# Attention stage of a graph network kernel: edge projections, dots and sums one unit later than the step that feeds them, later steps two units later

**Profile.** The page is one execution under the profiler, slowest core; times in us unless marked ns, Lnnn a source line. Parts: engine busy times, 40 slices in busy tenths (PEclk is TensorE's granted clock), DMA queues, the critical chain, the costliest instruction groups (busy, mean ns, idle before and its releaser), DMA issues. The chain is left out here.

```text
span 3867.5 us, 89198 instructions
## 1 busy us (share of the span) xinstructions
PE 3141.1 (81%) x19833; PEld 2378.0 (61%) x19833; DVE 3208.9 (83%) x10124; ACT 2567.1 (66%) x5605; POOL 2448.0 (63%) x2399
## 2 busy tenths in 40 slices
PE   0011112999999995999999998999999999999993
PEld 0011111666666664888888886777777777777772
DVE  3877774777777777888888883799999999999997
ACT  0025665566665553888888885477887878878777
POOL 2014444777777773787878785566666666667662
PEclk9999999999999996999999998999999999999996
DMA  2037776777777774888888885567777777777773
GB/s 59 4 109 258 261 260 217 216 231 232 233 233 221 216 219 162 300 300 297 298 298 298 297 298 202 181 210 228 233 229 233 234 227 234 227 232 233 228 231 115
DMA packets 492578, 869.36 MB, mean 225 GB/s; under 512 B 71082, under 2 KB 99256, under 8 KB 492364
## 3 DMA queue, kind: packets, MB, share of 16 engines
q1 hardware_dynamic: 452124, 813.78, 64.5%
q0 software_dynamic: 38752, 53.67, 5.7%
q10 hardware_dynamic: 1600, 0.80, 0.1%
HBM read 584.09 MB, written 309.39 MB: 231 GB/s over the span
## 5 line engine op out<-in xcount | busy, mean ns | idle before, releaser
L1870 POOL DMA_INDIRECT att_rows<-h,att_slot_src x588 | 700.9, 1192 | 217.4 <-issue 145.8
L1110 POOL DMA_INDIRECT conv_rows<-messages,conv_slot_src x588 | 616.7, 1049 | 201.6 <-issue 174.3
L1879 POOL TENSOR_TENSOR att_scaled<-att_n1n,k_g_row 128x512 f32<-128x512 f32 x196 | 250.7, 1279 | 290.8 <-ACT att_n1n L1998 277.2
L795 POOL TENSOR_SCALAR msg_y_out<-msg_x_in,msg_inverse,msg_offset 128x128 f32<-128x128 f32 x196 | 162.6, 842 | 374.9 <-DVE msg_offset L757 374.9
L1197 ACT ACTIVATE conv_own_x<-conv_y_in,k_roots 128x128 f32<-128x128 f32 x784 | 250.3, 390 | 184.6 <-DMA conv_y_in<-messages 183.8
L1998 ACT ACTIVATE att_n1n<-att_n,att_small,att_guess 128x128 f32<-128x128 f32 x784 | 339.6, 484 | 2.5 <-DVE att_small L2173 2.5
L2011 ACT ACTIVATE att_out_sb<-att_n,att_small,att_guess 128x128 f32<-128x128 f32 x784 | 338.7, 486 | 1.2 <-DVE att_small L2173 1.1
L811 PE MATMUL msg_edges<-msg_ones,msg_hot 96*128 96x1 bf16 x588 | 46.9, 172 | 325.5 <-DVE msg_hot L738 325.5
L1473 POOL TENSOR_SCALAR emb_x_out<-emb_mixed,emb_small 128x128 f32<-128x128 f32 x392 | 222.3, 575 | 136.1 <-DVE emb_small L1437 136.1
L1482 POOL TENSOR_TENSOR emb_x_biased<-emb_x_out,k_bt_row 128x512 f32<-128x512 f32 x196 | 249.1, 1271 | 72.7 <-DVE emb_x_out L1446 71.3
L1032 DVE TENSOR_TENSOR conv_hot<-c_lane,k_slot_rel 128x384 f32<-128x384 f32 x196 | 109.4, 558 | 205.3 <-PE conv_sum_ps L212 205.3
(11 more groups left out here) (219 smaller groups left out, 10062.9 us busy)
## 6 DMA issues: line engine op xcount, KB each, us to landing
msg_x_in<-in_x SPq DMA_DIRECT2D x49, 1024.0 KB
messages<-msg_y_out SPq DMA_DIRECT2D x49, 1024.0 KB, 5.1
conv_y_in<-messages SPq DMA_DIRECT2D x196, 256.0 KB
conv_scale_in<-scale_rows SPq DMA_DIRECT2D x196, 256.0 KB, 3.7
outT<-conv_o_out SPq DMA_DIRECT2D x196, 256.0 KB, 3.9
emb_x_in<-in_x SPq DMA_DIRECT2D x196, 256.0 KB
emb_o_in<-outT SPq DMA_DIRECT2D x196, 256.0 KB, 2.9
x<-emb_x_biased SPq DMA_DIRECT2D x196, 256.0 KB
```

What stands on the lines that cost most here:

```text
L1110: pool.indirect_dma_start(out=rows[:, s.slot, t, :], out_offset=None, in_=y, in_offset=bass.IndirectOffsetOnAxis(ap=slot_src[:, s.slot, t: ...
L1870: pool.indirect_dma_start(out=rows[:, s.slot, c, :], out_offset=None, in_=h, in_offset=bass.IndirectOffsetOnAxis(ap=slot_src[:, at:at + 1] ...
L1879: pool.tensor_tensor(scaled[:, b], n1n[:, b], k["g2_row"][:].unsqueeze(1).to_broadcast([P, TILES, D]), ALU.mult).then_inc(scaled_ready, 1)
```

**Timings so far.**

| what | value |
|---|---|
| time, median of 3 runs | 3853.07 us (3850.91 to 3853.49) |
| profiled execution, its own time | 3869.26 us |
| span of the profiled execution | 3867.5 us |
| TensorE (PE) busy, whole span | 3141.1 us, 81% |
| VectorE (DVE) busy, whole span | 3208.9 us, 83% |
| ScalarE (ACT) / GpSimd (POOL) busy, whole span | 66% / 63% |
| 3000 to 3200 us, in `attend`: PE / DVE / ACT / POOL busy | 199.02 / 197.70 / 159.97 / 138.27 us of 200 |
| granted TensorE clock in that stretch | 1.00 |
| 2700 to 3700 us: units of `attend` done (count of L1988) | 141 |
| 2700 to 3700 us: `total` on DVE, L2124, 128x32 | 36 times, mean 1273 ns; shortest in the stage 204 ns |

**Computes.**

```python
h = relu(_ln(x @ W1 + b1, g1, bt1))
row, col = (edge_index[0], edge_index[1])
h_src = h[row]
ef = concatenate([h_src, h[col]], axis=1)
edge_weights = sigmoid(relu(ef @ We1 + be1) @ We2 + be2)[:, 0]
aggr = segment_sum(edge_weights[:, None] * h_src, col, num_segments=n)
gate = sigmoid(concatenate([h, aggr], axis=-1) @ Wg + bg)
h_new = gate * aggr + (1.0 - gate) * h
return _ln(h_new, g2, bt2)      # then x = layernorm(x + this)
```

**Modification.** The lags of nearly all functions behind the edge copy change. On TensorE `pairs` goes from lag 1 to 2, `dot` from 3 to 4, `sum_rows` from 3 to 5, `gates` from 5 to 7 and `turn_n1` from 7 to 9; the other engines follow, and `weigh` and `weigh_hot` go from 3 to 4. The order of the calls in each list, the buffers and the waits stay. The gather stays at lag 1.

```diff
-  over_units(sp, units, [(1, load_rel), (2, load), (4, load_hT), (4, load_keep), (AHEAD + 13, load_x1), (AHEAD + 23, store)], RING)
+  over_units(sp, units, [(1, load_rel), (2, load), (5, load_hT), (6, load_keep), (AHEAD + 15, load_x1), (AHEAD + 25, store)], RING)
...
-  over_units(pool, units, [(1, gather), (AHEAD + 15, scale)], RING)
+  over_units(pool, units, [(1, gather), (AHEAD + 17, scale)], RING)
...
   over_units(pe, units, delayed(AHEAD, [
-      (3, dot), (5, gates), (1, turn_edges), (7, turn_n1), (3, sum_rows), (1, pairs)]), RING)
+      (4, dot), (7, gates), (1, turn_edges), (9, turn_n1), (5, sum_rows), (2, pairs)]), RING)
...
   over_units(act, units, delayed(AHEAD, [
-      (3, weigh), (5, squash), (1, copy_edges), (14, lambda s: apply1(s, 0)), (7, copy_n1), (14, lambda s: apply1(s, 1)),
-      (22, lambda s: apply2(s, 0)), (1, rectify), (22, lambda s: apply2(s, 1))]), RING)
+      (4, weigh), (7, squash), (1, copy_edges), (16, lambda s: apply1(s, 0)), (9, copy_n1), (16, lambda s: apply1(s, 1)),
+      (24, lambda s: apply2(s, 0)), (2, rectify), (24, lambda s: apply2(s, 1))]), RING)
...
   over_units(dve, units, [(0, copy_slots)] + delayed(AHEAD, [
-      (9, ends_batch(total), NEXT), (10, refine(3), NEXT), (4, differ), (9, ends_batch(square), NEXT), (10, refine(4), NEXT),
-      (0, picks), (9, ends_batch(widen), NEXT), (10, refine(5), NEXT), (3, keep), (9, ends_batch(halve), NEXT),
-      (10, refine(6), NEXT), (3, weigh_hot), (9, ends_batch(estimate), NEXT), (10, refine(7), NEXT), (6, multiply),
-      (9, refine(0), NEXT), (10, refine(8), NEXT), (6, mix), (9, refine(1), NEXT), (10, refine(9), NEXT),
-      (16, residual), (9, refine(2), NEXT), (10, refine(10), NEXT), (16, measure2), (10, refine(11), NEXT),
-      (8, measure1), (10, ends_batch(shift), NEXT)]), RING)
+      (11, ends_batch(total), NEXT), (12, refine(3), NEXT), (6, differ), (11, ends_batch(square), NEXT), (12, refine(4), NEXT),
+      (0, picks), (11, ends_batch(widen), NEXT), (12, refine(5), NEXT), (5, keep), (11, ends_batch(halve), NEXT),
+      (12, refine(6), NEXT), (4, weigh_hot), (11, ends_batch(estimate), NEXT), (12, refine(7), NEXT), (8, multiply),
+      (11, refine(0), NEXT), (12, refine(8), NEXT), (8, mix), (11, refine(1), NEXT), (12, refine(9), NEXT),
+      (18, residual), (11, refine(2), NEXT), (12, refine(10), NEXT), (18, measure2), (12, refine(11), NEXT),
+      (10, measure1), (12, ends_batch(shift), NEXT)]), RING)
```

**After the run.** New time over old: 1.0551, so slower.

The changed kernel takes 4063.64 us (median of 4 runs, 4062.73 to 4063.72); the kernel before took 3851.99 us in the same comparison (4 runs, 3847.92 to 3853.49). The ratio is 1.0551 (95% interval 1.0532 to 1.0569), or 212 us more. The profiled execution has a span of 4061.9 us.

What follows compares the result with a forecast made beforehand. TensorE (99.5% busy) and DVE (98.9%) were both nearly full, with DVE, slowed by the scale, setting the pace. 178 x 0.6 = 107 us plus a few us for the ramp gave 3962 us, range 3858 to 3995.

Steps and rivals of the forecast that it cites:

- The direction, slower: Sign of the whole change: slower at chance 0.80, against faster 0.09 and within 0.2% 0.11.
- The step that failed in size: DVE in the stage: stops of 1.2 us a unit replace 0.5, unit 7.7 us; 178 x 0.6 = 107 us.
- the 178 units of the prediction: Units that have gather and scale together, each taken to lose 0.6 us.
- The place: Scale on GpSimd starts at 3208.8 to 3209.2, after the sum's end at 3204.9, over DVE's two-input operations.
- DVE's work without the stops: DVE's unit less the stops it already has: 7.0 - 0.5 us, before 1.2 is added.
- TensorE's old waits for the mask: TensorE waiting on the one-step chain from dot to sum: 8.6 us in 1000, about 12 us removed.
- the two added steps at the end: Two more steps at the stage's end, where DVE is full: a cost of a few us.

**Why the prediction was wrong.**

**The main cause, and what was right.** The change slowed the kernel from 3852 to 4064 us, and 177 of these 212 us came because it moved the sum of a unit from the step of its mask to one step later, two steps in all. A gather reuses the buffer of a summed unit, so it now had to wait for the sum of the step before; and GpSimd's multiply by `g2`, the scale, which is called behind the gather, slid from DVE's `bn_stats` onto DVE operations that cannot run beside it. The prediction said so, and the runs show it: with the scale called ahead of the gather, and nothing else changed, the changed kernel took 3882.41 us, 181 us less. With the late gather put alone into the kernel before, that kernel took 4100.55 us. With three quarters of the scale left out, and DVE's loop moved as told below, the changed kernel took 3851.95 us, where it takes 4028.74 with the loop moved alone. The direction, slower, was right.

**The step that failed in size.** The prediction took 1.2 us a unit as DVE's stop in place of 0.5, and from that a unit of 7.7 us and 107 us in all. Measured in the changed kernel without the instruction fetches told below it was 1.53 us in place of 0.60, and a unit took 8.11 us instead of 7.10; over the 178 units of the prediction that is 180 us, and the kernel took 177 us more than before (4028.74 against 3851.24 us). The 1.2 us came from the scale's own duration, 1.27 us, and from a place where GpSimd had been idle ahead of it. Where the scale follows a gather at once, DVE's stop begins before the scale's record does: a small operation of 0.18 us (L2161) stood from 3201.18 to 3202.80 us, the scale ran from 3201.46 to 3202.74. The place was also a little off: the scale was expected 3.9 to 4.3 us behind the end of the sum, and started 5.0 us behind it, as the first gather begins 0.87 us after that end; it met two-input operations all the same. DVE's work without the stops, taken as 6.5 us a unit, was 6.42.

**The term that was missing.** With the larger lags fewer operations run in the steps ahead of DVE's loop, and so the loop begins 57 instructions earlier in DVE's stream. From then on its instructions are fetched again in each turn, 5 packets of 8192 bytes, and DVE stands about 3 us at each turn's start, 44.5 us in 1000. With 46 instructions added ahead of the loop, the changed kernel took 4028.74 us, 34.9 us less. The prediction had nothing on this. By these runs the 212 us are 177 us of stops under the scale and 35 us of fetches; with both causes removed the changed kernel took 3848.96 us.

The Trainium skill, Runtime: NRT & Kernel Launch, section Instruction fetch mechanics, says that a taken branch whose target is not in the current two-page window forces a fetch of the target page before execution goes on. By that rule it is the place of the loop that matters and not only its length, and the traces agree: the changed kernel's loop of 348 instructions is fetched in each turn, and not with 46 instructions ahead of it; the loop of the kernel before, 346 instructions, is not fetched, and is with 72 ahead of it. How large the window is these runs do not show.

**The gain and the ramp.** The prediction put TensorE's old waits for the mask at about 12 us over the stage, to be gained, and the two added steps at the end at a few us, to be lost. With the scale first and the loop moved, a unit took 7.04 us instead of 7.09 (10 to 13 us over 196 units), and the time from TensorE's last turn of rows to the end was 95.5 us instead of 83.7. The first was right; the second, 12 us, was larger than "a few". They cancel about: 3848.96 us against 3851.24.

**The granted clock** is 0.92 in the changed kernel's stretch and 0.94 with the loop moved, where DVE is 98% busy and so sets the pace anyway. In the changed kernel DVE's busy time and its stops at the turns of the loop are together 98% of the stretch too (936.49 and 44.5 of 1000 us), so the lower clock needs no term of its own; with the scale first and the loop moved it is 1.00.

**What to carry to other kernels.**

A changed lag moves every wait on a recycled buffer, on engines that the change doesn't name: write down for each ring which step now frees the place, and then where the operations called behind that wait come to lie beside the other engines' work. Where GpSimd and DVE are both in use in each step, call GpSimd's elementwise work ahead of anything that can be held up, or see that it falls on DVE operations that it doesn't stop. A loop that gets slower by a few us in each turn, with idle time that has no releaser at its first instruction, is to be looked up in the instruction queues; a few dozen instructions ahead of it can make or remove that.

**What the runs showed of the hardware.**

**What the scale stops on DVE.** Not only operations with two inputs from SBUF (L2055, L2065, L2103, L2129, L2161) stood still under the scale. A TENSOR_SCALAR with one input did so too, here in the kernel with the late gather alone:

```profile
3201.79 1.60 DVE L2143 TENSOR_SCALAR att_bits<-att_small 128x32 int32<-128x32 int32 x1
3202.05 1.29 POOL L1879 TENSOR_TENSOR att_scaled<-att_n1n,k_g_row 128x512 f32<-128x512 f32 x1
```

L2143 takes 0.17 us by itself. In the kernel before, where the scale lies over `bn_stats` and `changeT`, which reads PSUM, neither was stopped: 288 and 680 ns at most in 1000 us, with medians of 275 and 673. The Trainium skill, SBUF — State Buffer, section SBUF: two separate sides, describes this as an exclusive lock on a shared port pair, which a DVE operation in a two-port mode or with two SBUF inputs contends for with GpSimd. The trace agrees in kind. It says that the lock is held "for the whole instruction"; here the stop also took in some time ahead of the scale's record, while the last gather of the step ended: L2143 above starts 0.26 us ahead of the scale and should have ended before it, and in the changed kernel three masks of 0.87 us together took 2.69, a stop of 1.82 us for a scale of 1.28. Whether the gather's end is what holds DVE there was not tried.

**A short stop of DVE can cost TensorE far more than itself.** In the kernel before with only its loop moved, a stop of 3.5 us on DVE led to a wait of 3.36 us on TensorE and some 10 us at a granted clock of 0.50, and a unit went from 7.09 to 8.13 us, about 120 us in the whole run. With the mask one step ahead of the sum such stops cost 33 to 35 us in the whole run.

**Where the loop must not lie** was not mapped. Five places were run: counted from the kernel before, the loop starts 10, 11 or 57 instructions earlier, at the same place, or 72 later. Only the loops at 57 earlier and 72 later were fetched in each turn. That the instruction queue with these packets is DVE's is concluded from the stops on DVE, and from the packets coming and going as DVE's loop was moved; the profile does not name it.
